# Residual by four float32 transposes, an unrolled item loop, a rearranged setup and redrawn slots in a float32 attention block with a grid update

## The chip, the cores and the metric

One core of a Trainium2 chip. The metric is the device time of one launch in microseconds, the median of several runs.

## What is computed

32 items x of 256 rows by 256 columns, 16 heads of 16, a feed-forward of 1024, then a finite-difference update of the 256 by 256 grid:

```python
scale, shift = split(silu(sin_emb(timestep)) @ W_ada + b_ada)
x = ln(src) * (1.0 + scale) + shift
q, k, v = x @ Wq + bq, x @ Wk + bk, x @ Wv + bv                 # 16 heads of 16
scores = q k^T / 4 + attention_bias;  scores = where(src_mask, -inf, scores)
ctx = softmax(scores) @ v
x = x + (ctx @ Wo + bo)                                         # the residual
h = ln(x) * g2 + beta2
x = x + gelu2(h @ W1 + b1) @ W2 + b2                            # z * sigmoid(1.702 z)
Af, Bf = A_grid * x, B_grid * x
df = -(grad(Af[0], 1) + grad(Af[1], 2)) + 0.5 * (grad2(Bf[0], 1) + grad2(Bf[1], 2) + cross terms of Bf[2])
out = max(x + df * dt, 0)
```

## The kernel before

Every engine runs its own program over the items. A body serves three items at once: attention of item i, projection, normalisation and feed-forward of item i-1 (`post`), the grid update of item i-2 (`sten`), and the norm, x transposes and q, k products of item i+1 (`nxt`). It has 32 slots, two for each head; in the even ones TensorE makes the scores of a head, VectorE adds the bias and takes the maximum, ScalarE makes the exponentials, in the odd ones the probabilities of an earlier head are transposed and copied out of PSUM. Everything else stands at a slot named in the tables `AT_...`, which fix only its order within its own engine; between engines semaphores decide. Float32 products use high and low float32r parts, three matmuls each; q and k parts are scattered by 12 DMAs for each half of the heads into tiles Qs and Ks. Items 2 to 29 are in a hardware loop of 14 passes, two items each; the others are written out.

Of the kernel before, what the change touches and what calls it, by code (L numbers as in the profile page):

```python
# [14 lines left out]
ALU = mybir.AluOpType  # L15
# [9 lines left out]
P = 128  # L25
# [36 lines left out]
def build(nc, x, itok, fside, dt, mask, W_ada, b_ada, Wq, bq, Wk, bk, Wv, bv, Wo, bo, W1, b1, W2, b2,  # L62
          g2, beta2, A_grid, B_grid, freqs, stencils, selector, out):
    ctx = ExitStack()
    with ctx:
# [8 lines left out]
        ident_r = sb("ident_r", [P, P], F32R)  # L74
# [30 lines left out]
        xTf = sb("xTf", [P, NC, S])  # L105
# [4 lines left out]
        qkf = xTf  # L110
# [62 lines left out]
        ld_e = sem("ld_e")  # L173
        ld_c = sem("ld_c")
# [14 lines left out]
        s_nm1 = sem("s_nm1"); s_nm2 = sem("s_nm2"); s_b1mm = sem("s_b1mm"); s_b1c = sem("s_b1c")  # L189
# [36 lines left out]

# [29 lines left out]
        def _(sp):  # L256
# [3 lines left out]
            def at(ap, i):  # L260
                return ap[i] if isinstance(i, int) else ap[bass.ds(i, 1)].rearrange("o a n -> (o a) n")
# [7 lines left out]
            def load_bias(i, n):  # L269
                c, e = n // 2, n % 2  # L270
                for t in range(NT):
                    rows = (fside[i] if isinstance(i, int) else
                            fside[bass.ds(i, 1)].rearrange("o h q k -> (o h) q k"))
                    part = rows[8 * c + e:8 * c + 8:2, t * P:(t + 1) * P, :].rearrange("h p k -> p h k")
                    sp.dma_start(bias[:, n % 2, :, t, :], part).then_inc(ld_bias[n], 16)

            def scatter(c):

                for s in range(2):
                    for r in range(PARTS):  # L280
                        for w, high_low in ((0, (0, 1, 0)), (1, (0, 0, 1))):
                            rows = slice(ROWS * s + HD * r, ROWS * s + HD * (r + 1))
                            into = Qs[rows, 4 * c:4 * c + 4, :] if w == 0 else Ks[rows, 8 * c + s:8 * c + 8:2, :]
                            sp.dma_start(into.bitcast(F32), qk[64 * s:64 * s + 64, high_low[r], w, :].bitcast(F32))\
                              .then_inc(scat[c], 16)

            def prologue():
# [4 lines left out]
                weights.append((W1, ring[:, 2048:4096].rearrange("p (k n) -> p k n", k=NC)))  # L292
# [8 lines left out]
                with nc.allow_non_contiguous_dma(reason="small vectors, once"):  # L301
# [4 lines left out]
                    for from_, into in ((b_ada.rearrange("(m p) -> p m", p=P), bad[:]),  # L306
                                        (bq.rearrange("(c p) -> p c", p=P), bqk[:, :, 0]),
                                        (bk.rearrange("(c p) -> p c", p=P), bqk[:, :, 1])):
                        sp.dma_start(into, from_).then_inc(ld_c, 16)
                    load_weight(1)  # L310
                    for from_, into in ((b1.rearrange("(m p) -> p m", p=P), b1c[:]),
# [20 lines left out]
                sp.wait_ge(s_xn, 2)  # L332
                load_src(1)
                for c in range(NC):
                    if c == 0:
                        sp.wait_ge(s_zero, 2)
                    sp.wait_ge(s_qhl, c + 1)
                    scatter(c)

            def body(j, par, att, nxt, post, sten):  # L340
                i = j * 2 + par
                for h in range(2 * H):
                    if nxt and h == AT_SP["src"] and not (isinstance(i, int) and i + 2 >= B):
                        by_itself(sp, (s_xn, (i + 2) * 2))
                        load_src(i + 2)
                    if nxt and h == AT_SP["mask"]:
                        by_itself(sp, (s_mneg, i + 1))
                        load_mask(i + 1)
                    for c in range(NC):
                        if nxt and h == AT_SP["scatter"][c]:  # L350
                            by_itself(sp, (s_qhl, (i + 1) * 2 + c + 1), (s_S, i * H + 8 * c + 8))
                            scatter(c)
                    for gr in range(NG):
                        if gr < 2 and nxt and h == AT_SP["bias"][gr]:
                            by_itself(sp, (s_exp, i * 32 + 8 * gr + 24))
                            load_bias(i + 1, gr)
                        if gr >= 2 and att and h == AT_SP["bias"][gr]:
                            by_itself(sp, (s_exp, i * 32 + 8 * gr - 8))
                            load_bias(i, gr)
                    if sten and h == AT_SP["store"]:  # L360
                        by_itself(sp, (s_relu, i - 1))
                        sp.dma_start(tok(at(out, i - 2)), zf[:]).then_inc(stored, 16)

            run(sp, prologue, body)
# [4 lines left out]
        def _(pool):  # L369
            def mask_values(i, par):  # L370

                waits = [(ld_mask, i * 16 + 16)]
                if not (isinstance(i, int) and i < 2):
                    waits.append((s_S, (i - 1) * H))
                by_itself(pool, *waits)
                pool.tensor_scalar(mneg[:, par], mask_w[:].bitcast(U8), NEG, 1.0, ALU.mult, ALU.mult).then_inc(s_mneg, 1)

            def power(mv, ve, rs, nm, s_mv, s_ve, s_rs, s_nm, s_used, i):

                waits = [(s_mv, (i + 1) * 2)]  # L380
                if not (isinstance(i, int) and i == 0):
                    waits.append((s_used, i * 2))
                by_itself(pool, *waits)
# [7 lines left out]
            def prologue():  # L391
# [11 lines left out]
            def body(j, par, att, nxt, post, sten):  # L403
                i = j * 2 + par
                b, d = i - 1, i - 2
                first = isinstance(b, int) and b == 0
                dfirst = isinstance(d, int) and d == 0
                u_in, t_in = u1[:, :, 1:S - 1], tt[:, :, 1:S - 1]
                for h in range(2 * H):
                    if nxt and h == AT_POOL["power1"]:  # L410
# [13 lines left out]
                    for f in range(NF // 2):  # L424
                        if post and h == AT_POOL["one_plus_tanh"][f]:
                            by_itself(pool, (s_tanh, b * 8 + 2 * f + 2))
# [41 lines left out]
            run(pool, prologue, body)  # L468
# [3 lines left out]
        def _(pe):  # L472
# [27 lines left out]
            def scores(i, par, n):  # L500
# [5 lines left out]
                if n >= 2 or not (isinstance(i, int) and i == 0):  # L506
# [7 lines left out]
            def transposed_probs(i, n):  # L514

                pe.wait_ge(s_exp, i * 32 + 2 * n + 2)
                if n >= 2 or not (isinstance(i, int) and i == 0):
# [7 lines left out]
            def context(i, par, gr):  # L525

                for on_act in (True, False):
                    sem_, value = evacuated(on_act, i, GROUP * gr + GROUP - 1)
                    if not (isinstance(value, int) and value == 0):
                        pe.wait_ge(sem_, value)  # L530
                if gr == 0:
                    pe.wait_ge(s_vev, i + 1)
                    if isinstance(i, int) and i == 0:
                        pe.wait_ge(s_b1c, 1)
                    else:
# [10 lines left out]
            def prologue():  # L546
# [25 lines left out]
            def body(j, par, att, nxt, post, sten):  # L572
                i = j * 2 + par
                b = i - 1
                zero = isinstance(i, int) and i == 0
                first = isinstance(b, int) and b == 0
                for h in range(2 * H):
# [3 lines left out]
                    if h % 2 == 1:  # L581
# [42 lines left out]
                    if post and h == AT_PE["wo"]:  # L624
# [56 lines left out]
            run(pe, prologue, body)  # L681
# [3 lines left out]
        def _(act):  # L685
# [7 lines left out]
            def x_normed(i):  # L693
                act.wait_ge(s_nm1, i + 1)
                if not (isinstance(i, int) and i == 0):
                    act.wait_ge(s_xT, i)
                if not (isinstance(i, int) and i <= 2):
# [3 lines left out]
            def x_evac(i, par):  # L701
# [3 lines left out]
                for c in range(NC):  # L705
                    if not (isinstance(i, int) and i == 0) and c == 0:
# [423 lines left out]
```

## Time and profile before

| what | value |
|---|---|
| time, median of 3 runs | 1464.18 us (1462.84 to 1466.89) |
| profiled execution: its own time, its span | 1461.07 us, 1459.2 us |
| TensorE matmuls (PE) busy | 1345.6 us, 92% of the span |
| ScalarE (ACT), VectorE (DVE), GpSimd (POOL) busy | 1071.6, 1030.5, 877.1 us |
| from 743 to 786 us: PE, ACT, DVE, POOL busy | 41.77, 33.85, 31.05, 27.93 us of 43 |
| from 20 to 40 us: PE busy, DVE busy | 9.07, 8.53 us of 20 |
| instruction queue q14 | 85 packets, 0.70 MB |

The busy shares are of one profiled execution. PEld is TensorE's weight load and overlaps its matmuls. Times in the timeline are us from the start of the span; what an idle engine waited for stands in brackets.

### The profile page before, as it was taken

To read this page: it belongs to the slowest core of one execution; us is meant where nothing else is said; L and a number is where in the kernel's file an instruction comes from. 1 tells how busy PE (TensorE), PEld (TensorE's weight loads), DVE (VectorE), ACT (ScalarE), POOL (GpSimd) and SP (SyncE) were. 2 spreads that over 40 slices of the span, in tenths; PEclk is the share of its full clock that TensorE was granted. 3 is DMA by queue.
4 is the path that set the end of the run, shared out by engine and by line. 5 is a ranking of instruction groups with operands and counts; after the bars stand their busy time and mean duration, and the time that the engine had idled before them with its cause. 6 is when DMAs were issued, how large, how long until landed. Compare 5 with 4: busy or idle time off the path is not lost. (4 is left out here: it accounts for less than half of the span.)

```text
span 1459.2 us, 40007 instructions
## 1 busy us (share of the span) xinstructions
PE 1345.6 (92%) x11312; PEld 1188.1 (81%) x11312; DVE 1030.5 (71%) x3787; ACT 1071.6 (73%) x3236; POOL 877.1 (60%) x1002
## 2 busy tenths in 40 slices
PE   3679999999999999999999999999999999999973
PEld 3568888888888888888888888888888888888863
DVE  5667777777777777777777777777777777777642
ACT  1567877877787777778778777777877778787731
POOL 2006665766666566665666666566666656666566
PEclk8889999999999999999999999999999999999987
DMA  8355654545555455556555455655556565544500
GB/s 250 111 149 138 177 147 148 144 136 157 145 174 146 154 144 131 157 145 173 147 156 142 132 157 147 169 147 158 140 132 158 151 162 153 154 138 133 145 8 14
DMA packets 231014, 210.45 MB, mean 144 GB/s; under 512 B 29536, under 2 KB 230400, under 8 KB 230912
## 3 DMA queue, kind: packets, MB, share of 16 engines
q1 hardware_dynamic: 230912, 209.47, 52.0%
q14 instruction: 85, 0.70, 0.2%
q8 instruction: 17, 0.28, 0.1%
HBM read 150.68 MB, written 8.39 MB: 109 GB/s over the span
## 5 line engine op out<-in xcount | busy, mean ns | idle before, releaser
L749 ACT ACTIVATE Pb<-bias,nmax 128x256 f32<-128x256 f32 x1024 | 510.6, 503 | 165.8 <-DVE nmax L969 143.8
L969 DVE CUSTOM_DVE_ANT_0 bias<-pS,bias 128x256 f32<-128x256 f32 x1024 | 388.9, 419 | 98.8 <-PE pS L511 70.7
L521 PE MATMUL pT<-ident,Pb 128*128 128x128 f32 x2048 | 310.6, 274 | 7.8 <-DVE PT L850 3.3
L511 PE MATMUL pS<-Ks,Qs 128*128 128x256 f32 x1024 | 303.4, 378 | 0.0
L521 PEld LDWEIGHTS pT<-ident,Pb 128*128 128x128 f32 x2048 | 236.8, 141 | 15.0 <-ACT PT L724 5.2
L478 PE MATMUL M<-hT,w_hl 128*128 128x256 f32 x1536 | 211.0, 287 | 2.7 <-DVE hT L1028 2.1
L511 PEld LDWEIGHTS pS<-Ks,Qs 128*128 128x128 f32 x1024 | 199.5, 195 | 15.8
L509 PE MATMUL pS<-mneg,ident_b 128*128 128x512 bf16 x512 | 198.8, 388 | 13.6 <-DMA Ks<-qk 9.7
L478 PE MATMUL M<-w_hl,g_hl 128*128 128x256 f32 x1536 | 203.5, 285 | 4.8 <-POOL g_hl L430 4.7
L724 ACT ACTIVATE PT<-pT 128x512 f32<-128x512 f32 x352 | 205.0, 582 | 0.0
L749 ACT ACTIVATION_READ_ACCUMULATOR Pb<-bias,nmax 128x1 f32 x1024 | 197.6, 193 | 0.0
L478 PEld LDWEIGHTS M<-hT,w_hl 128*128 128x128 f32 x1536 | 193.2, 191 | 3.8 <-DVE hT L1028 2.7
L478 PEld LDWEIGHTS M<-w_hl,g_hl 128*128 128x128 f32 x1536 | 191.7, 190 | 5.4 <-POOL g_hl L430 4.3
L430 POOL TENSOR_TENSOR g_hl<-th,g_hl 128x512 fp32r<-128x512 f32 x128 | 164.3, 1297 | 45.6 <-ACT g_hl L792 42.2
L384 POOL TENSOR_SCALAR ve<-mv 128x2 f32<-128x2 f32 x64 | 12.3, 192 | 250.9 <-issue 177.6
L850 DVE COPY PT<-pT 128x512 f32<-128x512 f32 x160 | 109.9, 687 | 65.3 <-PE pT L521 65.3
L427 POOL TENSOR_SCALAR th<-th 128x512 f32<-128x512 f32 x128 | 82.7, 646 | 104.5 <-ACT th L786 104.5
L541 PE MATMUL pCtx<-PT,V 128*32 128x256 f32 x2048 | 137.0, 385 | 1.7 <-ACT PT L724 1.3
L786 ACT ACTIVATE th<-M,b1s 128x256 f32<-128x256 f32 x256 | 107.0, 472 | 35.0 <-PE M L478 33.0
L1033 DVE SCALAR_TENSOR_TENSOR th<-M,b1c,th 128x256 f32<-128x256 f32 x256 | 111.4, 476 | 17.3 <-POOL th L427 17.3
L509 PEld LDWEIGHTS pS<-mneg,ident_b 128*128 128x128 bf16 x512 | 49.4, 97 | 74.8 <-DVE nmax L969 28.5
L690 ACT ACTIVATE xn<-x,nm,rs 128x256 f32<-128x256 f32 x64 | 35.0, 594 | 87.2 <-POOL nm L389 87.2
(137 smaller groups left out, 2344.5 us busy)
## 6 DMA issues: line engine op xcount, KB each, us to landing
bias<-fside SPq DMA_DIRECT2D x256, 512.0 KB, 4.7
Qs<-qk SPq DMA_DIRECT2D x384, 64.0 KB, 2.7
Ks<-qk SPq DMA_DIRECT2D x384, 64.0 KB, 2.7
src<-x SPq DMA_DIRECT2D x32, 256.0 KB, 4.9
out<-u SPq DMA_DIRECT2D x32, 256.0 KB, 5.0
mask_w<-mask SPq DMA_DIRECT2D x32, 64.0 KB, 4.5
PT<-W SPq DMA_DIRECT2D x1, 1024.0 KB, 10.6
grids<-B_grid SPq DMA_DIRECT2D x3, 256.0 KB, 6.1
```

Of the source, the lines that this page charges most:

```text
L430: pool.tensor_tensor(g_hl[:, 1, 2 * f:2 * f + 2], th[:, f % 2], g_hl[:, 0, 2 * f:2 * f + 2].bitcast(F32), ALU.subtract).then_inc(s_g, 1)
L478: last = mm(into, lhs[a], rhs[b], start=(k == 0 and m == 0), stop=(close and k == nk - 1 and m == 2))
L509: mm(pS[n % 2][:], ident_b[:], mneg[:, par], start=True, stop=False)
L511: last = mm(pS[n % 2][:, t, :], Qs[:, hd // 2, t * P:(t + 1) * P], Ks[:, hd, :], start=False, stop=(t == NT - 1))
L521: last = nc.tensor.transpose(pT[n % 2][:, k, t * P:(t + 1) * P], Pb[:, n % P_RING, t, k * P:(k + 1) * P], ident[:])
L541: last = mm(pC_[32 * q:32 * q + 32, c, :], V[:, k, head_of(n), :], PT[:, n % PT_RING, k, :], start=(e == 0 and k == 0), stop=(e == 1 and k ...
L724: act.activation(PT[:, n % PT_RING], pT[n % 2][:], ACT.Copy).then_inc(s_ptA, 1)
L749: act.activation(Pb[:, n % P_RING, t], bias[:, n // GROUP % 2, n % GROUP, t], ACT.Exp, scale=-1.0, bias=nmax[:, n, t:t + 1], accum_out=sum ...
L786: act.activation(th[:, f % 2, m], (M0, M1)[f % 2][:, m], ACT.Tanh, scale=GELU / 2, bias=b1s[:, 2 * f + m:2 * f + m + 1]).then_inc(s_tanh, 1)
L850: dve.tensor_copy(PT[:, n % PT_RING], pT[n % 2][:]).then_inc(s_ptD, 1)
L969: dve.tensor_tensor_reduce(out=bias[:, n // GROUP % 2, n % GROUP, t], in0=pS[n % 2][:, t], in1=bias[:, n // GROUP % 2, n % GROUP, t], scal ...
L1033: last = dve.scalar_tensor_tensor(out=th[:, f % 2, m], in0=(M0, M1)[f % 2][:, m], scalar=b1c[:, 2 * f + m:2 * f + m + 1], in1=th[:, f % 2, m],
```

## The change

- The residual was added in PSUM by eight float32r matmuls with an identity, from the high and low parts of x transposed. It is now added by four float32 matmuls marked as transposes, from `xTf` itself, which has two buffers and no longer shares its memory with `qkf`; `ident_r` is gone, and the waits follow.
- The loop and the waits that went with it (`by_itself`, each with an extra wait) are gone: all bodies are written out.
- Setup: W1 is loaded ahead of the second bias group, and its folded bias and its split move into item 0 (high parts on ScalarE, low parts on VectorE). The split of W2 goes from VectorE to ScalarE and GpSimd, that of the stencils to ScalarE. The first scatter is issued from two engines' queues, ahead of W2 and the grids; Ks is cleared by VectorE.
- The slots of all engines are redrawn.

Mechanical edits (`isinstance` tests and the like) are left out:

```diff
-AT_SP = {"src": 16, "mask": 7, "scatter": [7, 30], "bias": [7, 21, 2, 3], "store": 11}
-AT_POOL = {"power1": 0, "mask": 25, "power2": 16, "x2b": 30, "one_plus_tanh": [20, 20, 26, 28],
-           "g low": [23, 25, 31, 31], "u low": 12, "products": 1, "u1": 11, "u2": 0, "sides": 17, "side_sum": 19,
-           "centre_sum": 19}
-AT_PE = {"x.T": 7, "qk": [17, 28], "v": 7, "rec.T": 3, "rec spread": 4, "wo": 11, "h.T": 16,
-         "ffn1": [18, 19, 23, 26], "ffn2": [28, 32, 33, 33], "stencil": 14}
-AT_ACT = {"x.T": 11, "qk": [16, 29], "rec.T": 0, "rec spread": 1, "h.T": 14, "x": 0, "h": 13,
-          "tanh": [16, 19, 22, 25], "gelu high": [20, 22, 26, 27], "relu": 25}
-AT_DVE = {"norm1": 0, "x split": 15, "qk split": [19, 29], "v": 6, "rec": 1, "context": 4, "x2": 13, "h split": 16,
-          "gelu": [21, 22, 25, 27], "u high": 9, "edges": 4, "edge sums": 6, "z": 24, "x3": 33}
+AT_SP = {"src": 23, "mask": 7, "scatter": [10, 31], "bias": [11, 24, 6, 7], "store": 20}
+AT_POOL = {"power1": 0, "mask": 18, "power2": 15, "x2b": 28, "one_plus_tanh": [20, 24, 26, 27],
+           "g low": [25, 27, 30, 30], "u low": 12, "products": 11, "u1": 12, "u2": 5, "sides": 18, "side_sum": 18,
+           "centre_sum": 20}
+AT_PE = {"x.T": 13, "qk": [18, 28], "v": 8, "rec.T": 3, "rec spread": 6, "wo": 11, "h.T": 16,
+         "ffn1": [18, 19, 22, 26], "ffn2": [28, 33, 33, 35], "stencil": 14}
+AT_ACT = {"x.T": 12, "qk": [15, 28], "rec.T": 0, "rec spread": 5, "h.T": 13, "x": 1, "h": 13,
+          "tanh": [17, 19, 22, 25], "gelu high": [20, 22, 25, 28], "relu": 25}
+AT_DVE = {"norm1": 1, "x split": 13, "qk split": [19, 30], "v": 7, "rec": 0, "context": 6, "x2": 12, "h split": 15,
+          "gelu": [21, 23, 24, 26], "u high": 10, "edges": 5, "edge sums": 8, "z": 25, "x3": 35}
...
-        xTf = sb("xTf", [P, NC, S])
+        xTf = sb("xTf", [P, 2, NC, S])
...
-        qkf = xTf
+        qkf = sb("qkf", [P, 2, S])
...
-        def run(eng, prologue, body):
+        def run(prologue, body):
             prologue()
             body(0, 0, att=True, nxt=True, post=False, sten=False)
             body(0, 1, att=True, nxt=True, post=True, sten=False)
-            with eng.Fori(1, B // 2 - 1) as j:
+            for j in range(1, B // 2 - 1):
...
+        def scatter(eng, c, halves):
+
+            for s in halves:
+                for r in range(PARTS):
+                    for w, high_low in ((0, (0, 1, 0)), (1, (0, 0, 1))):
+                        rows = slice(ROWS * s + HD * r, ROWS * s + HD * (r + 1))
+                        into = Qs[rows, 4 * c:4 * c + 4, :] if w == 0 else Ks[rows, 8 * c + s:8 * c + 8:2, :]
+                        eng.dma_start(into.bitcast(F32), qk[64 * s:64 * s + 64, high_low[r], w, :].bitcast(F32))\
+                           .then_inc(scat[c], 16)
+
+        ring = PT[:].rearrange("p a t s -> p (a t s)")
+        w1_raw = ring[:, 2048:4096].rearrange("p (k n) -> p k n", k=NC)
+        sel_raw = ring[0:2 * H, 1536:1536 + NC * P]
...
-        def by_itself(eng, *waits):
-
-
-            for _, v in waits:
-                eng.compute_val(v)
-            eng.wait_ge(s_id, 3)
-            for s_, v in waits:
-                eng.wait_ge(s_, v)
...
                     load_weight(1)
+                    load_bias(0, 0)
+                    load_weight(2)
+                    load_mask(0)
                     for from_, into in ((b1.rearrange("(m p) -> p m", p=P), b1c[:]),
                                         (g2.rearrange("(c p) -> p c", p=P), g2c[:]),
                                         (beta2.rearrange("(c p) -> p c", p=P), be2c[:])):
                         sp.dma_start(into, from_).then_inc(ld_c, 16)
-                load_mask(0)
-                load_weight(2)
                 for from_, into in ((bv, bv_row), (bo, bo_row), (b2, b2_row), (dt, dt_row)):
                     sp.dma_start(into[:], from_.partition_broadcast(P)).then_inc(ld_c, 16)
-                sp.dma_start(scratch[0:2 * H, 7], selector.rearrange("h c p -> h (c p)")).then_inc(ld_c, 16)
-                load_bias(0, 0)
-                load_weight(3)
+                sp.dma_start(sel_raw, selector.rearrange("h c p -> h (c p)")).then_inc(ld_c, 16)
                 load_weight(4)
+                sp.wait_ge(s_zero, 3)
+                sp.wait_ge(s_qhl, 1)
+                scatter(sp, 0, (0,))
                 sp.wait_ge(s_cur, 1)
                 load_bias(0, 1)
+                sp.wait_ge(s_xn, 2)
+                load_src(1)
+                load_weight(3)
+                sp.wait_ge(s_qhl, 2)
+                scatter(sp, 1, (0, 1))
                 for q, into in enumerate(w2_raw):
                     sp.dma_start(into[:], W2[2 * q * P:2 * (q + 1) * P].rearrange("(k p) n -> p k n", p=P)).then_inc(ld_w2, 16)
...
-                sp.wait_ge(s_xn, 2)
-                load_src(1)
-                for c in range(NC):
-                    if c == 0:
-                        sp.wait_ge(s_zero, 2)
-                    sp.wait_ge(s_qhl, c + 1)
-                    scatter(c)
...
-                            by_itself(sp, (s_qhl, (i + 1) * 2 + c + 1), (s_S, i * H + 8 * c + 8))
-                            scatter(c)
+                            sp.wait_ge(s_qhl, (i + 1) * 2 + c + 1)
+                            sp.wait_ge(s_S, i * H + 8 * c + 8)
+                            scatter(sp, c, (0, 1))
...
+                pool.memset(Qs[:].bitcast(F32), 0.0).then_inc(s_zero, 1)
                 power(mv1, ve1, rs1, nm1, s_mv1, s_ve1, s_rs1, s_nm1, s_xn, 0)
-                pool.memset(Ks[:].bitcast(F32), 0.0).then_inc(s_zero, 1)
-                pool.memset(Qs[:].bitcast(F32), 0.0).then_inc(s_zero, 1)
                 pool.memset(V[:], 0.0).then_inc(s_zero, 1)
                 mask_values(0, 0)
...
+                    if i_zero and h in (18, 20, 22, 24):
+                        q = (h - 18) // 2
+                        pool.wait_ge(s_w2hi, q + 1)
+                        pool.tensor_tensor(w2_hl[:, 1, 2 * q:2 * q + 2], w2_raw[q][:],
+                                           w2_hl[:, 0, 2 * q:2 * q + 2].bitcast(F32), ALU.subtract).then_inc(s_w2, 1)
...
                 pe.wait_ge(s_xhl, 1)
                 qk_product(0, 0, 0, M1)
                 qk_product(0, 0, 1, M0)
+
+            def folded_bias():
                 pe.wait_ge(ld_w[4], 16)
-                pe.wait_ge(ld_c, 16 * 11)
-                w1_raw = PT[:].rearrange("p a t s -> p (a t s)")[:, 2048:4096].rearrange("p (k n) -> p k n", k=NC)
+                pe.wait_ge(ld_c, 16 * 8)
                 for f in range(NF):
                     for k in range(NC):
-                        last = mm(pC_[:, 0, f:f + 1], w1_raw[:, k, f * P:(f + 1) * P], be2c[:, k:k + 1],
+                        last = mm(M2[:, 0, f:f + 1], w1_raw[:, k, f * P:(f + 1) * P], be2c[:, k:k + 1],
                                   start=(k == 0), stop=(k == NC - 1))
                 last.then_inc(s_b1mm, 1)
...
+                    if zero and h == 5:
+                        folded_bias()
...
-                                for a in (0, 1):
-                                    last = mm(M0[:, t, c * P:(c + 1) * P], xT[:, 1 - par, a, c, t * P:(t + 1) * P],
-                                              ident_r[:], start=False, stop=(c == NC - 1 and a == 1))
+                                last = mm(M0[:, t, c * P:(c + 1) * P], xTf[:, 1 - par, c, t * P:(t + 1) * P],
+                                          ident[:], start=False, stop=(c == NC - 1), is_transpose=True)
                         last.then_inc(s_wo, 1)
...
-                    if not (isinstance(i, int) and i == 0) and c == 0:
-                        act.wait_ge(s_qhl, i * 2)
-                    act.activation(xTf[:, c], M1[:, c], ident_f, bias=cur[:, par, 2 + c:3 + c],
+                    if not (i < 2) and c == 0:
+                        act.wait_ge(s_wo, i - 1)
+                    act.activation(xTf[:, par, c], M1[:, c], ident_f, bias=cur[:, par, 2 + c:3 + c],
                                    scale=cur[:, par, c:c + 1]).then_inc(s_xTf, 1)
...
                 act.wait_ge(s_qk, i * 2 + c + 1)
-                if c > 0:
+                if c > 0 or not (i == 0):
                     act.wait_ge(s_qhl, i * 2 + c)
-                else:
-                    act.wait_ge(s_xhl, i + 1)
                 act.activation(qkf[:, 0], M[:, 0], ident_f, bias=bqk[:, c, 0:1], scale=HD ** -0.5).then_inc(s_qkf, 1)
...
+            def rest_of_setup(h):
+
+                if h in (3, 5):
+                    k = (h - 3) // 2
+                    if k == 0:
+                        act.wait_ge(ld_w[4], 16)
+                        act.wait_ge(ld_c, 16 * 8)
+                    act.activation(w1_hl[:, 0, k], w1_raw[:, k], ident_f, scale=g2c[:, k:k + 1]).then_inc(s_w1hi, 1)
+                if h == 17:
+                    act.wait_ge(ld_w2, 16 * len(w2_raw))
+                if h in (17, 19, 21, 23):
+                    q = (h - 17) // 2
+                    act.activation(w2_hl[:, 0, 2 * q:2 * q + 2], w2_raw[q][:], ACT.Copy).then_inc(s_w2hi, 1)
+                if h == 25:
+                    act.wait_ge(ld_g, 16 * 7)
+                if h in (25, 27):
+                    act.activation(sten_w[:, (h - 25) // 2], sten_raw[(h - 25) // 2][:], ACT.Copy)
...
+                act.wait_ge(s_zero, 3)
+                act.wait_ge(s_qhl, 1)
+                scatter(act, 0, (1,))
                 qk_evac(0, 1, M0)
...
+                dve.memset(Ks[:].bitcast(F32), 0.0).then_inc(s_zero, 1)
...
                 qk_split(0, 0)
-                w1_raw = ring[:, 2048:4096].rearrange("p (k n) -> p k n", k=NC)
-                dve.wait_ge(s_b1mm, 1)
-                link(dve.tensor_tensor(b1c[:], pC_[:, 0, 0:NF], b1c[:], ALU.add))
-                dve.tensor_scalar(b1s[:], b1c[:], GELU / 2, None, ALU.mult).then_inc(s_b1c, 1)
-                for k in range(NC):
-                    link(dve.tensor_scalar(w1_raw[:, k], w1_raw[:, k], g2c[:, k:k + 1], None, ALU.mult))
-                split_weight(4, w1_hl, w1_raw).then_inc(s_split, 1)
                 qk_split(0, 1)
...
-            def split_w2(q):
-                hi, lo = (w2_hl[:, a, 2 * q:2 * q + 2] for a in (0, 1))
-                link(dve.tensor_copy(hi, w2_raw[q][:]))
-                dve.tensor_tensor(lo, w2_raw[q][:], hi.bitcast(F32), ALU.subtract).then_inc(s_w2, 1)
-
             def rest_of_setup(h):
-                if h == 17:
-                    dve.wait_ge(ld_w2, 16 * len(w2_raw))
-                if h in (17, 19, 21, 23):
-                    split_w2((h - 17) // 2)
+                if h == 1:
+                    dve.wait_ge(ld_c, 16 * 8)
+                    link(dve.tensor_copy(sel[:].rearrange("h c p -> h (c p)"), sel_raw))
+                if h in (7, 9):
+                    k = (h - 7) // 2
+                    dve.wait_ge(s_w1hi, k + 1)
+                    dve.scalar_tensor_tensor(out=w1_hl[:, 1, k], in0=w1_raw[:, k], scalar=g2c[:, k:k + 1],
+                                             in1=w1_hl[:, 0, k].bitcast(F32), op0=ALU.mult,
+                                             op1=ALU.subtract).then_inc(s_w1, 1)
+                if h == 15:
+                    dve.wait_ge(s_b1mm, 1)
+                    link(dve.tensor_tensor(b1c[:], M2[:, 0, 0:NF], b1c[:], ALU.add))
+                    link(dve.tensor_scalar(b1s[:], b1c[:], GELU / 2, None, ALU.mult))
                 if h == 24:
                     dve.wait_ge(ld_g, 16 * 7)
-                if h in (24, 25):
-                    link(dve.tensor_copy(sten_w[:, h - 24], sten_raw[h - 24][:]))
                 if h in (26, 27):
...
-                        if post:
-                            dve.wait_ge(s_wo, i)
                         x_split(i + 1, 1 - par)
```

## Rows read from the trace of the kernel before

**Rows 1.** Timeline of TensorE: start, duration, engine, line, operation, tiles; one item.

```profile
725.95 0.60 PE L486 MATMUL M<-ident,xn 128*128 128x128 f32 x4
...
730.26 0.75 PE L635 MATMUL M<-ident_r,xT 128*128 128x128 f32 x4
...
731.57 0.74 PE L635 MATMUL M<-ident_r,xT 128*128 128x128 f32 x4
...
738.63 0.66 PE L486 MATMUL M<-ident,xn 128*128 128x128 f32 x4 [1.04 <-ACT xn L690]
...
768.34 0.60 PE L486 MATMUL M<-ident,xn 128*128 128x128 f32 x4
```

**Rows 2.** Waits of TensorE, whole span: us in total, times, longest.

```profile
PE M L486 <- ACT xn L690: 33.8, 31, 2.9
```

**Rows 3.** Timeline of VectorE and of TensorE at the start of the kernel.

```profile
33.89 2.29 DVE L893 TENSOR_TENSOR w_hl<-PT,w_hl 128x2048 fp32r<-128x2048 f32 x1
...
40.45 0.61 PE L509 MATMUL pS<-mneg,ident_b 128*128 128x512 bf16 x1 [9.71 <-DMA Ks<-qk]
```

More of the change, by code:

```diff
@@ L73, in build @@
         ident = sb("ident", [P, P])
-        ident_r = sb("ident_r", [P, P], F32R)
         ident_b = sb("ident_b", [P, P], BF16)
@@ L173, in build @@
         ld_e = sem("ld_e")
+        ld_a = sem("ld_a")
         ld_c = sem("ld_c")
@@ L188, in build @@
         s_split = sem("s_split")
-        s_nm1 = sem("s_nm1"); s_nm2 = sem("s_nm2"); s_b1mm = sem("s_b1mm"); s_b1c = sem("s_b1c")
+        s_nm1 = sem("s_nm1"); s_nm2 = sem("s_nm2"); s_b1mm = sem("s_b1mm")
+        s_w1hi = sem("s_w1hi"); s_w1 = sem("s_w1"); s_w2hi = sem("s_w2hi")
         s_stat1 = sem("s_stat1"); s_mv1 = sem("s_mv1"); s_ve1 = sem("s_ve1"); s_rs1 = sem("s_rs1")
@@ L260, in at @@
             def at(ap, i):
-                return ap[i] if isinstance(i, int) else ap[bass.ds(i, 1)].rearrange("o a n -> (o a) n")
+                return ap[i]
             def load_src(i):
@@ L271, in load_bias @@
                 for t in range(NT):
-                    rows = (fside[i] if isinstance(i, int) else
-                            fside[bass.ds(i, 1)].rearrange("o h q k -> (o h) q k"))
-                    part = rows[8 * c + e:8 * c + 8:2, t * P:(t + 1) * P, :].rearrange("h p k -> p h k")
+                    part = fside[i][8 * c + e:8 * c + 8:2, t * P:(t + 1) * P, :].rearrange("h p k -> p h k")
                     sp.dma_start(bias[:, n % 2, :, t, :], part).then_inc(ld_bias[n], 16)
[L277 to L285, printed above, removed]
             def prologue():
@@ L291, in prologue @@
                 weights.append((Wo, wo_w[:]))
-                weights.append((W1, ring[:, 2048:4096].rearrange("p (k n) -> p k n", k=NC)))
+                weights.append((W1, w1_raw))
                 weights.append((W_ada, scratch[:, 0:4, :].rearrange("p a b -> p (a b)").rearrange("p (k n) -> p k n", k=2)))
@@ L342, in body @@
                 for h in range(2 * H):
-                    if nxt and h == AT_SP["src"] and not (isinstance(i, int) and i + 2 >= B):
-                        by_itself(sp, (s_xn, (i + 2) * 2))
+                    if nxt and h == AT_SP["src"] and not (i + 2 >= B):
+                        sp.wait_ge(s_xn, (i + 2) * 2)
                         load_src(i + 2)
                     if nxt and h == AT_SP["mask"]:
-                        by_itself(sp, (s_mneg, i + 1))
+                        sp.wait_ge(s_mneg, i + 1)
                         load_mask(i + 1)
@@ L350, in body @@
                         if nxt and h == AT_SP["scatter"][c]:
-                            by_itself(sp, (s_qhl, (i + 1) * 2 + c + 1), (s_S, i * H + 8 * c + 8))
-                            scatter(c)
+                            sp.wait_ge(s_qhl, (i + 1) * 2 + c + 1)
+                            sp.wait_ge(s_S, i * H + 8 * c + 8)
+                            scatter(sp, c, (0, 1))
                     for gr in range(NG):
                         if gr < 2 and nxt and h == AT_SP["bias"][gr]:
-                            by_itself(sp, (s_exp, i * 32 + 8 * gr + 24))
+                            sp.wait_ge(s_exp, i * 32 + 8 * gr + 24)
                             load_bias(i + 1, gr)
                         if gr >= 2 and att and h == AT_SP["bias"][gr]:
-                            by_itself(sp, (s_exp, i * 32 + 8 * gr - 8))
+                            sp.wait_ge(s_exp, i * 32 + 8 * gr - 8)
                             load_bias(i, gr)
                     if sten and h == AT_SP["store"]:
-                        by_itself(sp, (s_relu, i - 1))
+                        sp.wait_ge(s_relu, i - 1)
                         sp.dma_start(tok(at(out, i - 2)), zf[:]).then_inc(stored, 16)
-            run(sp, prologue, body)
+            run(prologue, body)
             sp.wait_ge(stored, 16 * B)
@@ L370, in mask_values @@
             def mask_values(i, par):
[L372 to L375, printed above, removed]
+                pool.wait_ge(ld_mask, i * 16 + 16)
+                if i >= 2:
+                    pool.wait_ge(s_S, (i - 1) * H)
                 pool.tensor_scalar(mneg[:, par], mask_w[:].bitcast(U8), NEG, 1.0, ALU.mult, ALU.mult).then_inc(s_mneg, 1)
             def power(mv, ve, rs, nm, s_mv, s_ve, s_rs, s_nm, s_used, i):
[L380 to L383, printed above, removed]
+                pool.wait_ge(s_mv, (i + 1) * 2)
+                if i > 0:
+                    pool.wait_ge(s_used, i * 2)
                 pool.tensor_scalar(ve[:], mv[:, :, 1], EPS, 1.0, ALU.add, ALU.mult).then_inc(s_ve, 1)
@@ L405, in body @@
                 b, d = i - 1, i - 2
-                first = isinstance(b, int) and b == 0
-                dfirst = isinstance(d, int) and d == 0
+                first = b == 0
+                dfirst = d == 0
+                i_zero = i == 0
                 u_in, t_in = u1[:, :, 1:S - 1], tt[:, :, 1:S - 1]
                 for h in range(2 * H):
+                    if i_zero and h in (18, 20, 22, 24):
[3 more added lines that the diff above has]
+                                           w2_hl[:, 0, 2 * q:2 * q + 2].bitcast(F32), ALU.subtract).then_inc(s_w2, 1)
                     if nxt and h == AT_POOL["power1"]:
@@ L425, in body @@
                         if post and h == AT_POOL["one_plus_tanh"][f]:
-                            by_itself(pool, (s_tanh, b * 8 + 2 * f + 2))
+                            pool.wait_ge(s_tanh, b * 8 + 2 * f + 2)
                             pool.tensor_scalar(th[:, f % 2], th[:, f % 2], 1.0, 1.0, ALU.add, ALU.mult).then_inc(s_th1, 1)
@@ L466, in body @@
                         pool.tensor_tensor(t_in, t_in, pC[:, :, 1:S - 1], ALU.add).then_inc(s_tt, 1)
-            run(pool, prologue, body)
+            run(prologue, body)
         @block.tensor
@@ L505, in scores @@
                     pe.wait_ge(s_mneg, i + 1)
-                if n >= 2 or not (isinstance(i, int) and i == 0):
+                if n >= 2 or not (i == 0):
                     pe.wait_ge(s_ttr, i * 32 + 2 * n - 2)
@@ L516, in transposed_probs @@
                 pe.wait_ge(s_exp, i * 32 + 2 * n + 2)
-                if n >= 2 or not (isinstance(i, int) and i == 0):
+                if n >= 2 or not (i == 0):
                     pe.wait_ge(*evacuated((n - 2) % H in PT_ON_ACT, i, n - 2))
@@ L528, in context @@
                     sem_, value = evacuated(on_act, i, GROUP * gr + GROUP - 1)
-                    if not (isinstance(value, int) and value == 0):
+                    if not (value == 0):
                         pe.wait_ge(sem_, value)
@@ L532, in context @@
                     pe.wait_ge(s_vev, i + 1)
-                    if isinstance(i, int) and i == 0:
-                        pe.wait_ge(s_b1c, 1)
-                    else:
+                    if not (i == 0):
                         pe.wait_ge(s_cn, i)
@@ L574, in body @@
                 b = i - 1
-                zero = isinstance(i, int) and i == 0
-                first = isinstance(b, int) and b == 0
+                zero = i == 0
+                first = b == 0
                 for h in range(2 * H):
@@ L679, in body @@
                         last.then_inc(s_st, 1)
-            run(pe, prologue, body)
+            run(prologue, body)
         @block.scalar
@@ L694, in x_normed @@
                 act.wait_ge(s_nm1, i + 1)
-                if not (isinstance(i, int) and i == 0):
+                if not (i == 0):
                     act.wait_ge(s_xT, i)
-                if not (isinstance(i, int) and i <= 2):
+                if not (i <= 2):
                     act.wait_ge(s_hT, i - 2)
@@ L712, in qk_evac @@
                 act.wait_ge(s_qk, i * 2 + c + 1)
-                if c > 0:
+                if c > 0 or not (i == 0):
                     act.wait_ge(s_qhl, i * 2 + c)
-                else:
-                    act.wait_ge(s_xhl, i + 1)
                 act.activation(qkf[:, 0], M[:, 0], ident_f, bias=bqk[:, c, 0:1], scale=HD ** -0.5).then_inc(s_qkf, 1)
                 act.activation(qkf[:, 1], M[:, 1], ident_f, bias=bqk[:, c, 1:2]).then_inc(s_qkf, 1)
+            def rest_of_setup(h):
[14 more added lines that the diff above has]
+                    act.activation(sten_w[:, (h - 25) // 2], sten_raw[(h - 25) // 2][:], ACT.Copy)
             def probs_evac(i, n):
                 act.wait_ge(s_T, i * H + n + 1)
-                if not (isinstance(i, int) and i == 0 and n < PT_RING):
+                if i == 0 and 4 <= n < PT_RING:
+                    act.wait_ge(s_b1mm, 1)
+                    act.wait_ge(s_w1, NC)
+                if not (i == 0 and n < PT_RING):
                     act.wait_ge(s_ctx, i * NG + n // GROUP - 1)
@@ L739, in body @@
                 b = i - 1
-                zero = isinstance(i, int) and i == 0
-                first = isinstance(b, int) and b == 0
+                zero = i == 0
+                first = b == 0
                 for h in range(2 * H):
@@ L756, in body @@
                             probs_evac(b, n - 2 + H)
+                    if zero:
+                        rest_of_setup(h)
                     if nxt and h == AT_ACT["x"]:
@@ L795, in body @@
                         act.activation(zf[:], zf[:], ACT.Relu).then_inc(s_relu, 1)
-            run(act, prologue, body)
+            run(prologue, body)
         @block.vector
@@ L810, in column @@
             def column(i):
-                return slice(i, i + 1) if isinstance(i, int) else bass.ds(i, 1)
+                return slice(i, i + 1)
             def norm(i, from_, stat, mv, s_stat, s_mv, s_nm):
@@ L815, in norm @@
                     dve.bn_stats(stat[:, t], from_[:, t]).then_inc(s_stat, 1)
-                waits = [(s_stat, (i + 1) * 2)]
-                if not (isinstance(i, int) and i == 0):
-                    waits.append((s_nm, i))
-                by_itself(dve, *waits)
+                dve.wait_ge(s_stat, (i + 1) * 2)
+                if i > 0:
+                    dve.wait_ge(s_nm, i)
                 for t in range(NT):
@@ L831, in x_split @@
                 dve.wait_ge(s_xTf, (i + 1) * 2)
-                dve.tensor_copy(xT[:, par, 0], xTf[:]).then_inc(s_xhi, 1)
+                dve.tensor_copy(xT[:, par, 0], xTf[:, par]).then_inc(s_xhi, 1)
                 dve.wait_ge(s_xhi, i + 1)
-                dve.tensor_tensor(xT[:, par, 1], xTf[:], xT[:, par, 0].bitcast(F32), ALU.subtract).then_inc(s_xhl, 1)
+                dve.tensor_tensor(xT[:, par, 1], xTf[:, par], xT[:, par, 0].bitcast(F32), ALU.subtract).then_inc(s_xhl, 1)
             def qk_split(i, c):
@@ L839, in qk_split @@
                     dve.wait_ge(scat[0], (i + 1) * (16 * 4 * PARTS))
-                elif not (isinstance(i, int) and i == 0):
+                elif not (i == 0):
                     dve.wait_ge(scat[1], i * (16 * 4 * PARTS))
@@ L847, in probs_evac @@
                 dve.wait_ge(s_T, i * H + n + 1)
-                if not (isinstance(i, int) and i == 0 and n < PT_RING):
+                if i == 0 and 4 <= n < PT_RING:
+                    dve.wait_ge(s_b1mm, 1)
+                    dve.wait_ge(s_w1, NC)
+                if not (i == 0 and n < PT_RING):
                     dve.wait_ge(s_ctx, i * NG + n // GROUP - 1)
@@ L885, in prologue @@
                 dve.wait_ge(s_id, 3)
-                link(dve.tensor_copy(ident_b[:], ident[:]))
-                dve.tensor_copy(ident_r[:], ident[:]).then_inc(s_split, 1)
+                dve.tensor_copy(ident_b[:], ident[:]).then_inc(s_split, 1)
                 ring = PT[:].rearrange("p a t s -> p (a t s)")
@@ L959, in body @@
                 d = i - 2
-                zero = isinstance(i, int) and i == 0
-                first = isinstance(b, int) and b == 0
-                dfirst = isinstance(d, int) and d == 0
+                zero = i == 0
+                first = b == 0
+                dfirst = d == 0
                 for h in range(2 * H):
@@ L965, in body @@
                     if h % 2 == 0 and att:
-                        by_itself(dve, (s_S, i * H + n + 1), *([(ld_bias[n // GROUP], i * 32 + 32)] if n % GROUP == 0 else []))
+                        dve.wait_ge(s_S, i * H + n + 1)
+                        if n % GROUP == 0:
+                            dve.wait_ge(ld_bias[n // GROUP], i * 32 + 32)
                         for t in range(NT):
@@ L1040, in body @@
                         dve.wait_ge(s_x2b, (m + 1) * 2)
-                        if not (isinstance(m, int) and m == 0):
+                        if not (m == 0):
                             dve.wait_ge(s_zf, m)
@@ L1074, in body @@
                                                  op0=ALU.mult, op1=ALU.add).then_inc(s_zf, 1)
-            run(dve, prologue, body)
+            run(prologue, body)
 def _stencil_matrices(np):
```

6 lines of the change are left out of this document (3 added, 3 removed).

## The prediction

> In the middle of the kernel an item takes 42.39 us, from one transpose of x to the next [rows 1], and TensorE works for nearly all of it; VectorE, ScalarE and GpSimd each idle for nine us or more. So an item costs TensorE's work and its few waits.
>
> The residual now takes eight matmuls, 0.75 + 0.74 = 1.49 us an item. Four float32 transposes of the same size take 0.60 us where x is transposed [rows 1]. That removes 0.89 us from the engine that sets the pace. TensorE's one regular wait is before the transposes of h, for the normalised rows: 1.04 us [rows 1], 33.8 us in all [rows 2]. Moving the x transposes from slot 7 to 13 puts their 0.60 us between the output projection and this wait, which should shrink by about that; the rest, and new small waits from the redrawn slots, I leave as they are. Together about 1.5 us an item, 1.5 x 32 = 48 us.
>
> At the start the first scores begin at 40.45 us. The W1 split ends at 36.18 us on VectorE ahead of the second q, k split, and scatter 0 comes from one queue only, after W2 and the grids were issued [rows 3]. With W1 split inside item 0 and the scatter issued earlier from two queues, I expect the scores about 8 us sooner; item 0 gets the split work back on engines with room. Drain: no change.
>
> Sum: 1464 - 48 - 8 = 1408 us. The range covers a wait for h that goes wholly or not at all, and slots that cost a few tenths of a us per item. Removing the loop I price at nothing: no wait at its border shows.
>
> Strongest way to the other side: all bodies are now straight code, so instructions fetched once for 14 passes (0.70 MB before) must be fetched all along; if that stalled TensorE 2 us an item, the time would be 1408 + 64 = 1472 us.

## The result and the profile after

| kernel | time, median (lowest to highest) | against before, 95% interval |
|---|---|---|
| before | 1463.51 us (1461.19 to 1466.89) | |
| after | 1417.34 us (1416.31 to 1418.98) | 0.9684 (0.9662 to 0.9706) |

The change saved 46 us, 3.2%. The page of the kernel after, first its busy times, then its DMA queues:

```profile
span 1414.9 us, 34678 instructions
...
PE 1329.8 (94%) x11184; PEld 1172.9 (83%) x11184; DVE 1070.2 (76%) x3775; ACT 1086.1 (77%) x3244; POOL 888.4 (63%) x1005
...
q8 instruction: 91, 1.49, 0.5%
q14 instruction: 89, 0.73, 0.2%
```

TensorE is busy 16 us less and idle 28 us less, so most of the gain is idle time that went. Its timeline in the middle of the kernel after, which answers to [rows 1]: projection and residual, x transposes (the first L484), h transposes (the second), and the x transposes of the next item:

```profile
704.25 1.03 PE L631 MATMUL M<-wo_w,x 128*128 128x256 f32 x4
705.11 0.38 PE L633 MATMUL M<-ident,xTf 128*128 128x128 f32 x2
705.33 1.03 PE L631 MATMUL M<-wo_w,x 128*128 128x256 f32 x4
706.20 0.38 PE L633 MATMUL M<-ident,xTf 128*128 128x128 f32 x2
706.41 0.38 PE L507 MATMUL pS<-mneg,ident_b 128*128 128x512 bf16 x1
...
708.40 0.66 PE L484 MATMUL M<-ident,xn 128*128 128x128 f32 x4
708.89 0.38 PE L507 MATMUL pS<-mneg,ident_b 128*128 128x512 bf16 x1
...
712.59 0.66 PE L484 MATMUL M<-ident,xn 128*128 128x128 f32 x4 [0.28 <-ACT xn L688]
...
749.55 0.66 PE L484 MATMUL M<-ident,xn 128*128 128x128 f32 x4
```

An item takes 749.55 - 708.40 = 41.15 us (42.39 before), and the wait for the normalised rows is 0.28 us (1.04 before). The same projection in the kernel before:

```profile
729.59 1.03 PE L632 MATMUL M<-wo_w,x 128*128 128x256 f32 x4
730.26 0.75 PE L635 MATMUL M<-ident_r,xT 128*128 128x128 f32 x4
730.85 1.08 PE L632 MATMUL M<-wo_w,x 128*128 128x256 f32 x4
731.57 0.74 PE L635 MATMUL M<-ident_r,xT 128*128 128x128 f32 x4
732.16 0.39 PE L509 MATMUL pS<-mneg,ident_b 128*128 128x512 bf16 x1
```

From start to start, projection and residual took 732.16 - 729.59 = 2.57 us; they now take 706.41 - 704.25 = 2.16 us. The durations beside the starts include a pipelined tail that lies under the next row: the four 0.75 us matmuls that started at 730.26 gave way to the next at 730.85.

TensorE's longest waits of the kernel after over the whole span: us in total, times, longest. The third row answers to [rows 2], 33.8 us then; the 32 waits for the low parts of the products (g_hl) are nearly all new, the kernel before had two:

```profile
PE M L675 <- POOL u_hl L450: 14.6, 2, 10.5
PE M L476 <- POOL g_hl L428: 12.9, 32, 3.6
PE M L484 <- ACT xn L688: 10.5, 31, 2.2
```

At the start (answers to [rows 3]), the first scores, and the folded bias of W1 inside item 0:

```profile
30.47 0.61 PE L507 MATMUL pS<-mneg,ident_b 128*128 128x512 bf16 x1 [7.60 <-DMA Ks<-qk]
...
34.10 6.83 PE L565 MATMUL M<-be2c,PT 128*128 128x1 f32 x32
40.79 0.59 PE L507 MATMUL pS<-mneg,ident_b 128*128 128x512 bf16 x1
```

The scores begin 9.98 us sooner. The table follows one row of TensorE, the transpose of the softmax reciprocals, which comes once per item:

| stretch of the timeline, us | before | after | gained |
|---|---|---|---|
| start to the second of them | 127.52 | 119.64 | 7.88 |
| second to 31st, 29 items | 1231.54 | 1193.72 | 37.82 |
| from there to TensorE's last row | 91.65 | 93.10 | -1.45 |

The middle gives 37.82 us (42.47 to 41.16 us an item, 1.31 us), the start 7.9, and the drain, the stretch after the last full items, gives back 1.5.

### The profile page after: what moved, and what is told of

Its sections match the earlier page's. It is cut to its first block and busy times, and to the rows that moved or that the text cites. A ratio compares the mean times of both kernels' runs of the same rounds, so it can differ in the third digit from the quotient of the medians.

```text
span 1414.9 us, 34678 instructions
## 1 busy us (share of the span) xinstructions
PE 1329.8 (94%) x11184; PEld 1172.9 (83%) x11184; DVE 1070.2 (76%) x3775; ACT 1086.1 (77%) x3244; POOL 888.4 (63%) x1005
## 3 DMA queue, kind: packets, MB, share of 16 engines
q8 instruction: 91, 1.49, 0.5%
## 5 line engine op out<-in xcount | busy, mean ns | idle before, releaser
L476 PE MATMUL M<-w_hl,g_hl 128*128 128x256 f32 x1536 | 206.6, 287 | 14.8 <-POOL g_hl L428 12.9
L476 PE MATMUL M<-hT,w_hl 128*128 128x256 f32 x1536 | 207.3, 284 | 3.1 <-DVE hT L1046 1.9
L537 PEld LDWEIGHTS pCtx<-PT,V 128*32 128x32 f32 x2048 | 53.5, 109 | 45.9 <-issue 21.5
```

What stands on the lines that cost most here:

```text
L476: last = mm(into, lhs[a], rhs[b], start=(k == 0 and m == 0), stop=(close and k == nk - 1 and m == 2))
L537: last = mm(pC_[32 * q:32 * q + 32, c, :], V[:, k, head_of(n), :], PT[:, n % PT_RING, k, :], start=(e == 0 and k == 0), stop=(e == 1 and k ...
```

## The experiments

The kernel before, run again beside them, took 1464.5 and 1464.19 us instead of 1463.51, so a difference to the kernel after can be off by about 1 us.

**The residual put back** in the kernel after.

```diff
...
-                                last = mm(M0[:, t, c * P:(c + 1) * P], xTf[:, 1 - par, c, t * P:(t + 1) * P],
-                                          ident[:], start=False, stop=(c == NC - 1), is_transpose=True)
+                                for a in (0, 1):
+                                    last = mm(M0[:, t, c * P:(c + 1) * P], xT[:, 1 - par, a, c, t * P:(t + 1) * P],
+                                              ident_r[:], start=False, stop=(c == NC - 1 and a == 1))
...
                     if nxt and h == AT_DVE["x split"]:
+                        if post:
+                            dve.wait_ge(s_wo, i)
```

> The kernel after, with the residual alone put back: eight float32r matmuls with the identity from the high and low parts of x transposed. Counted from start to start in the two traces, projection and residual took 2.57 us an item before and 2.17 us after, so the eight matmuls cost 0.41 us more than the four transposes. Theory A (a 128-column pass costs about 0.107 us once the pipeline is full, in either form, so four fewer save 0.43 us): 1417 + 31 x 0.42 = about 1430 us. Rival B (the busy times 1.49 and 0.60 us are the cost, as the prediction had it, and the missing part was lost elsewhere): 1417 + 31 x 0.89 = about 1445 us.

Measured: 1433.85 us (1430.77 to 1434.72), 16.5 us more than after; the item takes 41.65 instead of 41.16 us. That is near theory A and far from B: of the 0.49 us an item, 0.41 us is the start-to-start difference and 0.07 us a longer wait for h. Its timeline:

```profile
712.61 1.03 PE L632 MATMUL M<-wo_w,x 128*128 128x256 f32 x4
713.29 0.75 PE L635 MATMUL M<-ident_r,xT 128*128 128x128 f32 x4
713.87 1.08 PE L632 MATMUL M<-wo_w,x 128*128 128x256 f32 x4
714.60 0.74 PE L635 MATMUL M<-ident_r,xT 128*128 128x128 f32 x4
...
721.44 0.66 PE L485 MATMUL M<-ident,xn 128*128 128x128 f32 x4 [0.35 <-ACT xn L690]
```

**The loop written out** in the kernel before, nothing else.

```diff
-            with eng.Fori(1, B // 2 - 1) as j:
+            for j in range(1, B // 2 - 1):
...
-            for _, v in waits:
-                eng.compute_val(v)
-            eng.wait_ge(s_id, 3)
```

> The kernel before, with its loop written out and the loop's extra waits gone, nothing else. Theory A (the loop cost nothing that mattered): within 3 us of before, 1461 to 1464 us; the item period stays 42.4 to 42.5 us. Rival B (the extra waits lengthened the chain from projection to the normalised rows, so part of the fall of TensorE's wait for them is the loop's): the wait of 1.04 us falls to 0.7 us or less, 1450 us or less. Rival C (straight code has to be fetched and stalls engines): slower, 1475 us or more.

Measured: 1456.57 us (1454.49 to 1459.0), ratio 0.9948 (0.993 to 0.9967) to before: 7.9 us faster, between A and B. C falls: the instruction queues now bring 1.51 + 0.73 MB instead of 0.28 + 0.70, and the usual item takes 42.22 us. Some take more; in the longest, 43.14 us, TensorE waited 0.91 us for ScalarE's copy of the transposed reciprocals; the 29 middle items average 42.31 us, 4.6 us less in all than before. A falls too. The wait for the normalised rows is 0.77 us, and from the first projection matmul to the h transposes it is 739.63 - 730.85 = 8.78 us, against 738.63 - 729.59 = 9.04 us with the loop:

```profile
730.85 1.03 PE L629 MATMUL M<-wo_w,x 128*128 128x256 f32 x4
...
739.63 0.65 PE L483 MATMUL M<-ident,xn 128*128 128x128 f32 x4 [0.77 <-ACT xn L687]
```

**The old slots** in the kernel after: the tables `AT_SP` to `AT_DVE` of before, nothing else.

> The kernel after, with the slot tables of before. Period before 42.47 us, after 41.16 us, difference 1.31 us; the residual explains 0.41. Theory A (the slots gave the rest, by a shorter wait for the normalised rows): the period goes to about 42.0 us, 1417 + 30 x 0.9 = about 1444 us. Rival B (the loop or the residual's other waits gave it): period below 41.5 us, under 1428 us.

Measured: 1440.1 us (1438.62 to 1442.32), 22.8 us more than after; the usual item takes 41.80 us, a few 41.9 to 42.4. Theory A by kind, somewhat less than it asked. The first scores come at 30.49 us, as in the kernel after, but the second transpose of the reciprocals, at 119.64 us there, comes at 126.96 us. From the first projection matmul to the h transposes it takes 729.70 - 721.35 = 8.35 us, and in the kernel after 712.59 - 704.25 = 8.34: the slots did not shorten that chain. They changed what TensorE does meanwhile:

```profile
721.35 1.03 PE L631 MATMUL M<-wo_w,x 128*128 128x256 f32 x4
...
729.70 0.66 PE L484 MATMUL M<-ident,xn 128*128 128x128 f32 x4 [0.76 <-ACT xn L688]
```

**The x transposes alone moved back** in the kernel after.

```diff
-AT_PE = {"x.T": 13,
+AT_PE = {"x.T": 7,
...
-AT_ACT = {"x.T": 12,
+AT_ACT = {"x.T": 11,
...
-AT_DVE = {"norm1": 1, "x split": 13,
+AT_DVE = {"norm1": 1, "x split": 15,
```

> The kernel after, with the transposes of x alone moved back: TensorE from slot 13 to 7, their copy on ScalarE from 12 to 11, the split on VectorE from 13 to 15. Theory A (they fill TensorE's time between projection and the transposes of h, 0.4 to 0.5 us from start to start): the wait there goes from 0.28 to about 0.7 us, the period to 41.6 us, 1417 + 30 x 0.45 = about 1431 us. Rival B (the wait fell because its chain became shorter by other slots, x2 and power2 one slot earlier): within 3 us of 1417 us.

Measured: 1444.09 us (1441.49 to 1445.14), 26.8 us more than after; the item takes 41.95 us, 0.79 more. Theory B falls. A has the direction, and its size was too small. The x transposes with the row before them, and the chain:

```profile
715.09 0.66 PE L519 MATMUL pT<-ident,Pb 128*128 128x128 f32 x4
715.84 0.66 PE L484 MATMUL M<-ident,xn 128*128 128x128 f32 x4
...
719.53 1.03 PE L631 MATMUL M<-wo_w,x 128*128 128x256 f32 x4
...
727.88 0.66 PE L484 MATMUL M<-ident,xn 128*128 128x128 f32 x4 [0.48 <-ACT xn L688]
```

From projection to h transposes it is 8.35 us again. The 0.50 us of the x transposes now stand outside that time, and TensorE is idle inside it instead. Only a part of that shows as the longer wait for h (0.48 against 0.28 us); 0.31 us more appears from start to start in the scores ahead of the stencil's matmuls and in the first of these (0.63 and 0.59 us against 0.43 and 0.48). Another 0.26 us is lost just ahead of the x transposes: the four probability transposes before them take 0.75 us from start to start instead of 0.49. The x transposes write the PSUM bank that holds the spread reciprocals (M1 in the kernel), and ScalarE copies these out until 715.79 us:

```profile
715.19 0.60 ACT L791 ACTIVATE rTs<-M 128x512 f32<-128x512 f32 x1
```

Together 0.50 + 0.26 = 0.76 of the 0.79 us. The 0.26 us belongs to this mixture of tables, with the spread at slot 6 and the x transposes at slot 7. The kernel before had the spread at slot 4, and there the x transposes came without delay, 0.44 us after the row before them:

```profile
725.51 0.60 PE L521 MATMUL pT<-ident,Pb 128*128 128x128 f32 x4
725.95 0.60 PE L486 MATMUL M<-ident,xn 128*128 128x128 f32 x4
```

So the move itself is worth about 0.5 us an item. That is why this run is slower than the one with all the old slots.

**The old setup** in the kernel after: loads, W1, W2 and stencil splits and the first scatter as before. The core of what is put back:

```diff
                 qk_split(0, 0)
+                w1_raw = ring[:, 2048:4096].rearrange("p (k n) -> p k n", k=NC)
+                dve.wait_ge(s_b1mm, 1)
...
+                split_weight(4, w1_hl, w1_raw).then_inc(s_split, 1)
                 qk_split(0, 1)
...
+                sp.wait_ge(s_xn, 2)
+                load_src(1)
+                for c in range(NC):
+                    if c == 0:
+                        sp.wait_ge(s_zero, 2)
+                    sp.wait_ge(s_qhl, c + 1)
+                    scatter(c)
```

> The kernel after with the setup of before: W1, W2 and stencils loaded and split as before, the first scatter from one queue after W2 and the grids. Slots, written-out bodies and the four transposes as after, so the period should stay 41.16 us. Theory A (the new setup's earlier first scores, 30.47 instead of 40.45 us, are mostly kept): 1417 + 7 to 10 = 1424 to 1427 us. Rival B (item 0 gives the head start back, since W1's folded bias, 6.8 us of TensorE, and the splits now stand inside it): 1417 to 1421 us.

Measured: 1422.76 us (1421.23 to 1424.4), 5.4 us more than after; the item takes 41.15 to 41.24 us. Neither theory in full: of the roughly 10 us by which the first scores come sooner, about half is kept. The second transpose of the reciprocals comes at 125.55 us, 5.9 us later than in the kernel after. The first scores in it:

```profile
40.13 0.98 PE L507 MATMUL pS<-Ks,Qs 128*128 128x256 f32 x2 [8.85 <-DMA Ks<-qk]
```

## Why the prediction was right, and where its terms were off

The forecast was 1408 us, 1391 to 1430, faster with a chance of 0.95; the kernel took 1417.34 us. The direction and the main place were right: the kernel is paced by TensorE, and 37.8 of the 44 us by which its timeline is shorter come from 29 middle items that each take 41.16 instead of 42.47 us. Three terms had the wrong size: the residual, the loop, and the start.

**The main cause** of the gain is that one chain became shorter and that TensorE now has work to do beside it. The chain runs from the first projection matmul over bias, statistics, power and normalisation to the transposes of h. It took 9.04 us before and takes 8.34 us now, and the transposes of x now stand inside it. The rest of the item, outside the chain, went from 33.43 to 32.82 us. So the 1.31 us an item is 0.70 us of a shorter chain and 0.61 us less outside it. Of the 0.61 us, 0.43 us is the x transposes: they and the values products behind them took 1.85 us from start to start (725.95 to 727.80), and these products alone now take 1.42 us (742.65 to 744.07). The other 0.18 us was not taken apart. What each part gave was measured by undoing it alone; the middle column is read from the profiled executions:

| part | cost, medians | of it in the 29 middle items | what it does to an item |
|---|---|---|---|
| new slots, undone in the kernel after | 22.8 us | 21.2 us | chain the same, 8.35 and 8.34 us; outside it 33.45 us with the old slots, 32.82 with the new |
| four transposes for eight matmuls, undone in the kernel after | 16.5 us | 14.1 us | chain 8.83 instead of 8.34 us; outside it 32.82 us in both |
| written-out loop, done in the kernel before | gained 7.9 us | 4.6 us | chain 9.04 to 8.78 us; outside it 33.4 us in both |
| new setup, undone in the kernel after | 5.4 us | 0.7 us | items unchanged |

They add to 52.6 us against 46.2 measured, so they overlap by some 6 us; in the middle items it is 40.6 against 37.8 us. Where the rest lies was not traced further.

**The wait for the normalised rows.** The prediction said that moving the x transposes from slot 7 to 13 puts their time between projection and the transposes of h, and that the wait shrinks by about that, 0.60 us. Right in kind: the wait fell from 1.04 to 0.28 us. With the x transposes alone moved back the kernel took 1444.09 us, 26.8 us more, while the time from projection to the h transposes stayed at 8.35 us. So the chain is a latency, and the 0.50 us of work put beside it did not lengthen it. Not all of the 26.8 us is what the move is worth. An item took 0.79 us more: 0.50 us is the transposes' own time, and 0.26 us a stall that only this mixture of old and new slots has, in which they wait for their PSUM bank while ScalarE copies the softmax reciprocals out of it; the kernel before had no such stall. The forecast size, 0.60 us, lies near the 0.61 us that an item gained outside the chain, but partly by luck. The transposes' own time is 0.50 us, and the wait fell by 0.76 us because the chain itself became shorter by 0.29 us more than the residual's 0.41, which was not forecast. Among the small waits that the prediction left as they are, one of 0.3 us an item arose for the low parts of the feed-forward's products (two waits before, 32 now), and one of 0.2 us ahead of the q, k products, for VectorE's step of the activation, went (30 waits, 7.3 us before; one of 1.0 us now).

**The residual, the step that failed.** The prediction took 1.49 and 0.60 us, busy times of groups of rows, as costs, and got 0.89 us an item. Between starts, projection and residual went from 2.57 to 2.16 us, 0.41 us. Putting the eight matmuls back cost 16.5 us, not 28. A group's duration goes on past the start of the next row, so adding durations counts that time twice. The trace shows it plainly: a matmul of 128 columns has a duration of 273 ns in the transposes, yet two of them start and give way within 0.22 us (705.11 to 705.33). The Trainium skill says in "TensorE: Matmul & The Clock Gate", "Step-by-step: what each phase is for", that the drain of one matmul overlaps the fill of the next. The trace agrees: 0.11 us each between starts.

**The loop was priced at nothing, and it was worth 7.9 us.** The prediction reasoned that no wait at its border shows. None does, but the loop acted at every item: its waits on computed values came with an extra wait, also between VectorE's statistics and GpSimd's power. With the loop written out the chain took 8.78 instead of 9.04 us. The 0.26 us is spread over the chain: 0.10 us up to VectorE's start on the projection's result, 0.05 in the statistics, 0.06 from the start of their last step to GpSimd's first, 0.05 in the power. GpSimd's row for the first step of the power had 177.6 us of idle time put down to "issue", which the prediction passed over: with the loop written out it is put down to VectorE's statistics, 260.0 us, so the idle time was no cost in itself. Whether the extra waits or the register arithmetic cost the time was not tried apart. Of the 7.9 us the profiled executions show 4.6 in the 29 middle items. The slower case of the prediction, fetching that stalls TensorE by 2 us an item, did not occur: with the loop written out the two instruction queues moved 2.24 MB instead of 0.98 and the kernel still ran faster. The 0.70 MB that the prediction named are one queue's, and they hardly grew (0.73 MB); the straight code came by the other, 0.28 to 1.51 MB. The Trainium skill, "Runtime: NRT & Kernel Launch", "Instruction fetch mechanics", states that the prefetch is sequential and that a taken branch to code outside the fetched pages stalls. For straight code the trace agrees: 2.24 MB came, and the kernel ran 7.9 us faster. A stall at the branch itself is not seen in any run here.

**The start.** Forecast: first scores 8 us sooner and the work given back on engines with room. They came 9.98 us sooner, at 30.47 us. But putting the old setup back cost only 5.4 us. One of the engines that got work was TensorE itself: the folded bias of W1 is 32 one-column matmuls that hold it from 34.10 to 40.79 us in the middle of item 0, and VectorE waits 5.3 us for scores there. It had stood before the first scores, under the wait for the scatter. The granted clock was also lower between the first scores and the first transpose of the softmax reciprocals, a row that comes once an item: 0.79 against 0.87 before; how much of the loss is the clock's is not shown. And the head start needs the new slots: with all the old slots put back the first scores still came at 30.49 us, but the second transpose of the reciprocals at 126.96 us, where the kernel before has it at 127.52 and the kernel after at 119.64.

**The sum.** The forecast gain was 56 us, TensorE's timeline is 44.2 us shorter. An item was to give 1.5 us and gave 1.31: 0.48 us less at the residual, 0.3 us more from the chain, of which the loop is 0.26. Over 29 middle items that is 5.5 us. For the start, the other three items and the drain the forecast had 8 + 3 x 1.5 = 12.5 us, and they gave 7.88 - 1.45 = 6.4 us. In the drain TensorE's rows take 93.10 us, 1.45 us more than before. That is not shown to be an effect of the change: with the old setup put back, which leaves the code of the drain as it is, it took 91.07 us, so profiled executions alone differ by 2 us there. With the old slots it took 87.68 us, 3.4 us less than the shortest of these, so the new slots probably cost the drain time.

## What to carry to other kernels

Price TensorE's work by the distance from start to start of the rows, up to the row after the group, never by the busy time of a group: here a group with 1.49 us of busy time gave way within 1.18 us, and replacing it gained 0.41 us rather than 0.89. Where TensorE has one regular wait, take the latency from the work that begins its chain to the row that waits, and place independent work inside that latency: 0.5 us of transposes moved there was worth about as much an item as halving the number of residual matmuls (0.49 us). A hardware loop can cost time inside every pass (0.26 us of a chain of 9.04 us here), without any gap at its border. And when one entry of a redrawn table is put back alone, look in the trace for stalls that neither kernel has, before its price is read: here 0.26 of 0.79 us were such a stall.

## What the runs showed of the hardware

- In these rows, at a granted clock of 1.00, a float32r matmul with 256 moving columns takes hardly more than one with 128. Twelve with 256 for the values take 1.42 us from start to start (0.118 us each). Four float32 transposes of 128 columns, two at a time, take 0.43 us (0.11 us each). Eight float32r matmuls with 128 in place of four such transposes cost 0.41 us more, so an estimate for the eight is 0.84 us, 0.105 us each. So short matmuls were paid by their number. That the 128-column form is held by the weight load was not tested.
- The start of a row after float32 matmuls depends on what follows: the four projection matmuls last 0.67 or 0.72 us to the next row when float32r matmuls follow and 0.86 us when transposes follow. Only sums up to the next row of the same kind can be compared.
- A float32 transpose accumulated onto float32 matmul results in one PSUM bank (start=False) adds to them: the residual needs four of them an item in place of the eight matmuls from separate high and low parts.
